# First tokens loaded in four pieces, later loads requested in turn, and one pair list on all partitions in a cross-attention and routed FFN kernel

## What was changed

The first token group is loaded by four requests, one for each batch, each with a semaphore of its own, and VectorE takes the statistics of a batch when its piece is there. The request of the second group waits until the fourth piece has landed, and the requests of the query bias and the mask, with everything behind them on SyncE, wait until Wq has landed. TensorE gathers only the pair numbers, now on all 128 partitions, instead of three lists. VectorE works out the batch number (pair * 171 shifted right by 10) and, by comparing each batch with the one before it, the flag "not the first pair of its batch"; each step waits for the one before it. GpSimd no longer makes the batch iota and the flags.

```diff
--- before.py
+++ after.py
@@ -129,17 +129,17 @@
             flags = sb1("flags", [PAIRS // 2, 2])
             act_bt = sb1("act_bt", [B, KT])
             none = sb1("none", [B, 1])
+            batches = sb1("batches", [P, LIST], i32)
             pre = sb1("pre", [B, KT + 1])
             pos = sb1("pos", [B, KT])
             idle = sb1("idle", [B, KT])
-            notfirst = sb1("notfirst", [B, KT])
             pair_id = sb1("pair_id", [B, KT])
-            batch_id = sb1("batch_id", [B, 1])
             iota_l = sb1("iota_l", [B, LIST])
             onehot = sb1("onehot", [B, KT, LIST])
             zrow = sb1("zrow", [P, W])
 
             s_x = [sem("x_loaded_0"), sem("x_loaded_1")]
+            s_x0 = [sem(f"first_x_loaded_{b}") for b in range(GB)]
             s_mask = sem("mask_pairs_loaded")
             s_var = sem("variances_ready")
             s_warm1 = sem("warm_ready_1")
@@ -171,9 +171,12 @@
                         sp.sem_inc(s_held, 1)
                     sp.dma_start(x_in[:, g % 2, :, :], groups[g]).then_inc(s_x[g % 2], 16)
 
-                tokens(0)
+                for b in range(GB):
+                    sp.dma_start(x_in[:, 0, b, :], groups[0, :, b, :]).then_inc(s_x0[b], 16)
                 sp.dma_start(wq_sb[:, :, :], wq).then_inc(s_w["wq"], 16)
+                sp.wait_ge(s_x0[GB - 1], 16)
                 tokens(1)
+                sp.wait_ge(s_w["wq"], 16)
                 sp.dma_start(bq_sb[:, :], bq).then_inc(s_w["bq"], 16)
                 sp.dma_start(pairs_in[:, :, :], mask_tiles.rearrange("(p s) q k -> p s (q k)", s=2)).then_inc(s_mask, 16)
                 tokens(2)
@@ -210,8 +213,7 @@
                           allow_small_or_imprecise_dtypes=True)
                 pool.iota(pair_id[:, :], pattern=[[1, KT]], base=0, channel_multiplier=KT,
                           allow_small_or_imprecise_dtypes=True)
-                pool.iota(batch_id[:, :], pattern=[[0, 1]], base=0, channel_multiplier=1,
-                          allow_small_or_imprecise_dtypes=True)
+
 
                 pool.memset(zrow[:, 0:D], 0.0)
                 then(pool.memset(zrow[:, D:W], float(DUMMY)))
@@ -232,8 +234,6 @@
                 then(pool.memset(pre[:, 0:1], 0.0))
                 for t in range(KT):
                     then(pool.tensor_tensor(pre[:, t + 1:t + 2], pre[:, t:t + 1], act_bt[:, t:t + 1], ALU.add))
-                then(pool.tensor_scalar(notfirst[:, :], pre[:, 0:KT], 0.5, None, ALU.is_gt))
-
                 pool.tensor_scalar(idle[:, :], act_bt[:, :], -2.0 * LIST, 2.0 * LIST, ALU.mult, ALU.add)\
                     .then_inc(s_pre, 1)
 
@@ -247,8 +247,11 @@
 
                 def normalise(g):
                     j = g % 2
-                    dve.wait_ge(s_x[j], 8 * (g - j) + 16)
+                    if g:
+                        dve.wait_ge(s_x[j], 8 * (g + j))
                     for b in range(GB):
+                        if g == 0:
+                            dve.wait_ge(s_x0[b], 16)
                         dve.bn_stats(stats[:, b, :], x_in[:, j, b, :]).then_inc(s_o1, 1)
                     dve.wait_ge(s_o1, order(g, GB))
                     dve.sem_inc(s_held, 1)
@@ -293,12 +296,22 @@
                     last = dve.tensor_scalar(onehot[:, t, :], iota_l[:, :], pos[:, t:t + 1], None, ALU.is_equal)
                 last.then_inc(s_hot, 1)
                 dve.wait_ge(s_list, 1)
-                dve.tensor_copy(pair_list[:, :], ps[0:1, 1, 0:LIST])
-                dve.tensor_copy(batch_list[:, :], ps[0:1, 0, 256:256 + LIST])
+                dve.tensor_copy(pair_list[:, :], ps[0:1, 3, 0:LIST])
+                dve.tensor_scalar(batches[:, :], ps[:, 3, 0:LIST], 171.0, None, ALU.mult).then_inc(s_o1, 1)
+                dve.wait_ge(s_o1, k0 + 3)
+                dve.tensor_scalar(batches[:, :], batches[:, :], 10, None, ALU.arith_shift_right).then_inc(s_o1, 1)
+                dve.wait_ge(s_o1, k0 + 4)
+                dve.tensor_copy(batch_list[:, :], batches[0:1, :])
+                dve.tensor_copy(later[:, :], batches[:, :]).then_inc(s_o1, 1)
+                dve.wait_ge(s_o1, k0 + 5)
+                dve.tensor_tensor(floor[:, 1:LIST], later[:, 1:LIST], later[:, 0:LIST - 1], ALU.is_equal)
+                dve.memset(floor[:, 0:1], 0.0).then_inc(s_o1, 1)
+                dve.wait_ge(s_o1, k0 + 6)
                 dve.tensor_copy(count[:, 0:1], ps[0:1, 2, 0:1])
                 dve.tensor_scalar(count[:, 1:2], ps[0:1, 2, 0:1], -2.0, None, ALU.add)
-                dve.tensor_copy(later[:, :], ps[:, 3, 0:LIST])
-                dve.tensor_scalar(floor[:, :], ps[:, 3, 0:LIST], 1.0, -FLOOR, ALU.subtract, ALU.mult)\
+                dve.tensor_copy(later[:, :], floor[:, :]).then_inc(s_o1, 1)
+                dve.wait_ge(s_o1, k0 + 7)
+                dve.tensor_scalar(floor[:, :], later[:, :], 1.0, -FLOOR, ALU.subtract, ALU.mult)\
                     .then_inc(s_lists, 1)
 
             @block.scalar
@@ -375,13 +388,7 @@
                 project(g, range(DC - 1))
                 pe.wait_ge(s_hot, 1)
                 for t in range(KT):
-                    pe.matmul(ps[0:1, 1, 0:LIST], pair_id[:, t:t + 1], onehot[:, t, :],
-                              start=(t == 0), stop=(t == KT - 1))
-                for t in range(KT):
-                    pe.matmul(ps[0:1, 0, 256:256 + LIST], batch_id[:, :], onehot[:, t, :],
-                              start=(t == 0), stop=(t == KT - 1))
-                for t in range(KT):
-                    last = pe.matmul(ps[:, 3, 0:LIST], notfirst[:, t:t + 1].to_broadcast([B, P]), onehot[:, t, :],
+                    last = pe.matmul(ps[:, 3, 0:LIST], pair_id[:, t:t + 1].to_broadcast([B, P]), onehot[:, t, :],
                                      start=(t == 0), stop=(t == KT - 1))
                 last.then_inc(s_list, 1)
                 project(g, range(DC - 1, DC))
```

## The computation

```python
# x_q = layernorm(x), x_k = x_v = ctx, 16 heads of 32
Q = (einsum('btd,od->bto', x_q, Wq) + bq)          # K, V likewise from the context
scores = einsum('bhqd,bhkd->bhqk', Q, K) / sqrt(dh)
scores = where(attn_mask[:, None, :, :], -inf, scores)
out = einsum('bhqk,bhkd->bhqd', softmax(scores), V)
x = x + einsum('btd,od->bto', out, Wo) + bo
...
gates = softmax(xt @ gate_w)                       # xt = layernorm(x), 8 experts, top 2
h = gelu(einsum('nd,edh->enh', xt, w1) + b1)
y = einsum('enh,ehd->end', h, w2) + b2
x = x + einsum('end,ne,n->nd', y, sel, tok_w)
```

## Where the time went without the edit

| | |
|---|---|
| median of 3 runs | 1029.94 us (1027.83 to 1030.02) |
| the profiled execution | 1032.63 us, span 1031.1 us |
| TensorE (PE) busy | 961.0 us, 93% of the span |
| VectorE (DVE) busy | 693.2 us, 67% |
| ScalarE (ACT) busy | 459.9 us, 45% |
| chain that ended last | PE 77%, DVE 3%, DMA 2%, ACT 2%, issue 2% |

### Its profile

The page is one execution under the profiler, slowest core; times in us unless marked ns, Lnnn a source line. Parts: engine busy times, 40 slices in busy tenths (PEclk is TensorE's granted clock), DMA queues, the critical chain, the costliest instruction groups (busy, mean ns, idle before and its releaser), DMA issues.

```text
span 1031.1 us, 25063 instructions
## 1 busy us (share of the span) xinstructions
PE 961.0 (93%) x6906; PEld 671.7 (65%) x6907; DVE 693.2 (67%) x1577; ACT 459.9 (45%) x1857; POOL 220.6 (21%) x309
## 2 busy tenths in 40 slices
PE   4999979999999999999999987999879999999990
PEld 2566557777777777777777744666556667667650
DVE  3573127888888888888898855666745644335775
ACT  1233225776667766677666752244432332222210
POOL 1001001111111111111111113156524652222220
PEclk9899988999999999999999998999979999999995
DMA  9621023445122221222212133566335663336978
GB/s 210 183 65 32 1 64 117 141 156 171 56 64 59 62 63 55 65 56 64 63 55 65 46 129 113 172 214 200 128 115 184 212 218 123 129 132 190 298 256 310
DMA packets 59931, 129.84 MB, mean 126 GB/s; under 512 B 12449, under 2 KB 23457, under 8 KB 59282
## 3 DMA queue, kind: packets, MB, share of 16 engines
q1 hardware_dynamic: 46706, 91.43, 30.3%
q0 software_dynamic: 12464, 36.64, 9.7%
q10 hardware_dynamic: 720, 1.31, 0.3%
HBM read 86.17 MB, written 45.01 MB: 127 GB/s over the span
## 4 chain that ended last, share of the span: by engine, by line
PE 77%; DVE 3%; issue 2%; DMA 2%; ACT 2%; SPq 0%; DVEq 0%; ACTq 0%; POOL 0%; POOLq 0%
PE ps L884 14%; PE ps L892 13%; PE ps L1071 10%; PE ps L1086 9%; PE ps L919 8%; PE ps L1011 7%; PE ps L908 4%; PE ps L929 4%; PE ps L1061 2%; PE ps L938 2%; PE ps L1020 1%; PE ps L1079 1%; DMA a_in<-moe_dram 1%; PE ps L1002 1%; PE ps L1029 1%
## 5 line engine op out<-in xcount | busy, mean ns | idle before, releaser
L1155 ACT ACTIVATE a_all<-s_all,m_neg 100x121 f32 (+1 forms) x624 | 237.3, 382 | 54.1 <-DVE m_neg L1298 54.1
L884 PE MATMUL ps<-ctx_sb,shared 128*128 128x121 f32 x1248 | 164.4, 282 | 2.9 <-issue 2.9
L884 PEld LDWEIGHTS ps<-ctx_sb,shared 128*128 128x128 f32 x1248 | 152.9, 197 | 4.1 <-issue 4.0
L892 PE MATMUL ps<-shared,ctx_sb 128*121 128x512 f32 x312 | 145.2, 608 | 0.0
L1155 ACT ACTIVATION_READ_ACCUMULATOR a_all<-s_all,m_neg (+1 forms) x624 | 116.8, 187 | 0.0
L1287 DVE COPY aT<-ps 121x400 f32<-121x400 f32 x156 | 85.9, 570 | 43.3 <-DVE o_norm L1366 28.2
L1232 ACT ACTIVATE oT<-ps 128x512 f32<-128x512 f32 x57 | 34.0, 597 | 176.7 <-PE ps L1061 174.3
L1071 PE MATMUL ps<-w_sb,oT 128*128 x456 | 111.8, 389 | 0.8 <-ACT oT L1232 0.8
L1086 PE MATMUL ps<-w_sb,hT 128*128 x228 | 107.5, 594 | 1.9 <-DVE hT L1578 1.9
L1281 DVE TENSOR_TENSOR s_all<-ps,mask_add 100x484 f32 (+1 forms) x156 | 98.1, 651 | 0.3 <-PE ps L908 0.3
L919 PE MATMUL ps<-ident,a_all 100*121 100x100 f32 x624 | 94.2, 284 | 3.8 <-ACT a_all L1155 3.6
(11 more groups left out here) (229 smaller groups left out, 1270.6 us busy)
## 6 DMA issues: line engine op xcount, KB each, us to landing
ctx_sb<-ctx_tiles SPq DMA_DIRECT2D x78, 242.0 KB, 2.5
ctx_sb<-sent_dram SPq DMA_DIRECT2D x57, 257.0 KB, 2.8
a_in<-moe_dram SPq DMA_DIRECT2D x17, 512.0 KB, 4.9
w_sb<-w SPq DMA_DIRECT2D x16, 512.0 KB, 4.4
attn_dram<-o_norm POOLq DMA_DIRECT2D x39, 200.0 KB, 2.5
x_in<-x SPq DMA_DIRECT2D x8, 800.0 KB
a_in<-attn_dram SPq DMA_DIRECT2D x25, 256.0 KB, 4.2
x_res<-x SPq DMA_DIRECT2D x25, 256.0 KB, 2.9
```

The costliest lines, as they stand in the source:

```text
L884: last = pe.matmul(ps[:, KPS, c * KW:(c + 1) * KW], wk_sb[:, k, c * P:(c + 1) * P], keys_in[:, k, :], start=(k == 0), stop=(k == DC - 1))
L892: last = pe.matmul(ps[0:KW, VPS, :], vals_in[:, k, :], wv_sb[:, k, :], start=(k == 0), stop=(k == DC - 1))
L1155: last = act.activation(a_all[:, k, :], s_all[:, i % 2, k, :], ACT.Exp, bias=m_neg[:, k:k + 1], accum_out=l_tile[:, i % 2, k:k + 1])
```

## Timing with the edit

The edit saved 0.66% of the run time.

The kernel after took 1022.65 us (median of 7 runs, 1019.4 to 1023.49) and the kernel before, in 7 runs beside it, 1028.68 us (1026.36 to 1030.02). The ratio is 0.9934, with a 95% interval of 0.9918 to 0.9949. That is 6.8 us less, where the forecast was 4.5 us less; by the two medians it is 6.0 us. The profiled execution of the kernel after took 1023.49 us with a span of 1021.9 us, 9.2 us under the span of before. That pair of traces stands further apart than the medians do: the profiled execution of before took 1032.63 us, above all 7 of its timed runs.

The account below looks back on a forecast made before the run. TensorE was taken to set the end, with 77% of the chain of waits; 4.1 us (lists) + 0.4 us (start) = 4.5 us off 1029.94, so 1025.4 us, range 1022.0 to 1028.4.

Parts of the forecast that it names:

- The lists give 4.1 us.: Opening stage: gathering one list instead of three takes 4.1 us off TensorE's queue; the last quarter projection starts as much earlier.
- The longer work on VectorE stays hidden.: End of opening stage: VectorE's added steps issue the first context load some 2 us later, without delaying the first key matmul.
- The loads give 0.4 us, as the third group lands when it did.: Kernel start: first projection 2 to 4 us earlier, but the third group lands at about the same time; gain 0.4 us.

## Looking back

### Why the prediction had the direction right and the gain too small

The forecast was 4.5 us less, and 6.8 us less was measured (ratio 0.9934, 0.9918 to 0.9949): 4.1 us by the lists were forecast, 0.4 us by the loads, and nothing else.

**The main cause.** The measured gain is mainly the removal of 24 of the 36 matmul instructions by which TensorE gathers the lists in the opening stage. With the change of the lists alone the kernel took 7.3 us less than before (ratio 0.9929, 0.9908 to 0.995); with the change of the loads alone 1.4 us less (0.9986, 0.9968 to 1.0005). With 24 matmul instructions of the same size put back into the changed kernel, 3.2 us (on 128 rows) or 3.8 us (on 32 rows) of its 6.8 us were gone. So the lists hold between half of the gain and all of it; what was left with the 24 put back, 3.6 or 3.0 us, includes what the loads give.

**"The lists give 4.1 us."** The direction was right, and so was the main path: work taken from TensorE's queue. The size was luck. TensorE spent 120.88 to 125.02 us on the pair and batch lists, and without them it reached the first pair's value matmuls 4.5 us sooner after the first list matmul (16.24 instead of 20.78 us; 4.9 us with the lists alone changed). But this comes out near 4.1 only because things that the forecast left out nearly cancel:

- The clock. In the kernel before TensorE ran 36 list matmul instructions on 32 rows, and the granted clock went from 1.00 to 0.50, so the quarter projection behind them took 5.69 us. With 12 it stayed at 1.00 and took 2.95 us, 2.7 us less. The flags list itself gained 0.6 us in the same way (2.90 against 2.29 us). The cause was tested: with the lists written on 128 partitions instead of one the clock still fell; with the list gathered three times in the changed kernel it fell; with 24 matmuls on 128 rows there in place of 24 on 32 rows it stayed at 1.00. Whether it is the rows in use or the values, nearly all zeros in these lists, was not tested apart. The Trainium skill, "TensorE: Matmul & The Clock Gate", section "What's actually happening", says that the gate sets the clock by how busy the array has been recently and names 1.2 and 2.4 GHz as its two states. The traces agree on the two levels, and add that these matmuls on 32 rows can fill TensorE's time and still let it fall.
- The end of the opening block. TensorE was idle 2.85 us ahead of the attention stage before and 4.47 us after, 1.6 us more.
- The first key matmuls. Behind that longer gap they ran at a granted clock of 0.50 for their first 3.3 us and took 6.75 us instead of 5.43, 1.3 us more; before, part of them ran at half clock too (0.58 in the first 2.6 us).

4.75 us earlier at the last quarter (4.14 by the two lists, the rest by the third, 2.29 instead of 2.90 us) and 2.74 by its clock, less 1.6 and 1.3, leave the 4.5 us.

**"The longer work on VectorE stays hidden."** This step was wrong. It reckoned 2 us more on VectorE and asked when the context load lands, and the load was not what counted: the attention stage begins only when every engine has left the opening block, and SyncE leaves it after its third request (two for the context, one for the mask). VectorE's added steps took 1.2 us: from the end of the last list matmul to SyncE's first request it was 2.31 us before and 3.52 us after. Before, SyncE's last request began at 131.26 us, ahead of ScalarE's last copy, which ended at 134.17. After, the last quarter had become shorter and VectorE's chain longer, and SyncE's third request ended at 126.27, 1.4 us behind the copy (124.87). When SyncE was released as soon as the pair list was copied, earlier than in the kernel before, the gap went back to 2.85 us, the first key matmuls to 5.43 us, and the kernel took 1019.38 us (0.9897 of before, 0.9869 to 0.9925). The earlier release is worth 2.9 us in the trace (16.24 against 13.30 us from the first list to the first values). The step failed together with the clock: with the list gathered three times in the changed kernel VectorE's chain was as long, but the last quarter at half clock took 5.17 us, ScalarE's copy ended at 131.78 us, SyncE's request at 130.97, and the gap was 2.85 us.

**"The loads give 0.4 us, as the third group lands when it did."** By the traces this term was too small; the timed runs with the loads alone (3.3 us less to 0.5 us more) do not exclude it. The first projection began 1.95 us earlier (18.14 to 16.19), at the lower end of the 2 to 4 us that were forecast: statistics of three pieces were done before the fourth landed at about 9.2 us. And the third group did take most of that back: its transposes began at 40.85 us before and 40.24 after. But TensorE came to the lists 1.8 us earlier. Two differences are seen. The third group's load came sooner on the whole: the transposes began at 40.85, 40.91 and 40.97 us in the three kernels with the old loads, at 38.25 to 41.44 us, 39.9 in the mean, in the five with the new ones. The mask ahead of it landed 28.9 us after its request at 2.94 us before, and 16.5 us after its request at 13.31 us in the changed kernel, about 2 us earlier. And from these transposes to the next projection it was 3.1 to 3.5 us with the old loads and 2.5 to 3.5 with the new, as the clock fell sooner or later there. Over the eight kernels traced the first list matmul came at 120.6 us in the mean with the old loads and at 118.6 with the new. The Trainium skill, "DMA: Bandwidth & Descriptors", section "Queues, rings and completion order", says that each DMA engine takes the descriptors of a ring in order. That goes with a third group that can hardly come ahead of the 2268.8 KB of mask that were requested before it in either version, and the traces agree: the mask landed at about 31.8 and 29.8 us, and the third group was waited for until 36.58 and 35.97. No run moved the mask behind it.

**What no step named.** From the first to the second pair's values the four kernels whose last quarter had been at half clock took 22.0 to 23.8 us, and the four where it had been at full clock 20.8 each. In this stretch, too, the clock falls for a while, for longer in the first four (0.50 from 154 to 164 us in the kernel before, about 148 to 152 in the kernel after). It is a difference of eight single traces that goes with the clock in the last quarter; how the one leads to the other was not shown. It makes up 3.0 of the 9.2 us between the two traces. Single runs of one kernel lie several us apart, and the clock goes with that too: of 23 runs of the kernel before, the longest took 1033.01 us at a mean granted clock of 0.963 and the shortest 1024.44 us at 0.974. Whether it is this stretch that varies was not looked into.

**The share of the clock in the measured gain** is not clear of zero: the two kernels with 24 matmuls put back, one with the fall and one without, took 1026.22 and 1025.99 us. What the fall costs in the last quarter is given back where the gap and the first key matmuls are shorter. The shares of lists and loads are known to about 2 us each.

### What to carry to other kernels

A stretch of small matmuls costs more than its own time: look at the granted clock of the matmuls behind it, and at what those matmuls then wait for, before a gain is put down in full. Where a stage ends with all engines leaving a block, list the last instruction of every engine: work that is "hidden" behind a load can still set the end through the engine that only issues requests. And a result computed once on all partitions, from which the others are derived on an idle engine, cost TensorE no more than the same result on one partition (2.29 and 2.19 us here). The deriving was not free, as the requests waited for it: only what the first request needs should stand ahead of it.

### What was not expected of the hardware

TensorE's clock fell to 0.50 while the engine was busy without a gap, behind 24 to 36 matmul instructions on 32 rows and 200 columns (granted 1.00 up to 125.0 us, 0.78 to 127.8, 0.50 behind it in the kernel before). With 24 on 128 rows ahead of 12 on 32 rows it stayed at 1.00, and whether the output had one partition or 128 made no difference. The 128-row matmuls had dense values and the 32-row ones nearly all zeros, so it stays open which of the two counts.
